# Attention and a mixture of experts in one kernel: gate logits out of the attention product, and the first group's expert choice ahead of its second statistics

**Trace summary.** The page is one execution under the profiler, slowest core; times in us unless marked ns, Lnnn a source line. Parts: engine busy times, 40 slices in busy tenths (PEclk is TensorE's granted clock), DMA queues, the critical chain, the costliest instruction groups (busy, mean ns, idle before and its releaser), DMA issues.

```text
span 159.4 us, 4224 instructions
## 1 busy us (share of the span) xinstructions
PE 141.9 (89%) x1121; PEld 126.7 (80%) x1122; DVE 91.1 (57%) x405; ACT 55.8 (35%) x102; POOL 87.1 (55%) x138
## 2 busy tenths in 40 slices
PE   6889829999999998889899999999999999999820
PEld 6457829997589484779799999999999999995620
DVE  5379997627958871075465555555555555534263
ACT  3217435186865622022123333222222333323200
POOL 5533827505777777777557775545444445555000
PEclk9999995569999999999999999999999999999997
DMA  5999994000111233333321322222222222129366
GB/s 172 263 407 332 368 434 173 2 4 17 51 58 60 84 97 117 85 87 87 87 49 37 100 80 67 56 67 54 69 59 81 74 70 66 50 66 274 98 178 263
DMA packets 16734, 19.29 MB, mean 121 GB/s; under 512 B 2499, under 2 KB 13638, under 8 KB 16464
## 3 DMA queue, kind: packets, MB, share of 16 engines
q1 hardware_dynamic: 14448, 14.87, 30.2%
q0 software_dynamic: 2272, 4.27, 7.9%
HBM read 12.80 MB, written 6.78 MB: 123 GB/s over the span
## 4 chain that ended last, share of the span: by engine, by line
PE 56%; POOL 13%; DVE 11%; issue 6%; DMA 6%; ACT 3%; SPq 1%; DVEq 0%; POOLq 0%
PE bank L688 20%; PE bank L676 20%; POOL routed L444 12%; DMA acts_sb<-acts 4%; PE bank L670 2%; PE bank L620 2%; PE bank L501 2%; PE bank L608 2%; PE bank L574 2%; DVE stat L842 2%; ACT sent L756 2%; DMA xg<-routed 2%; PE bank L537 2%; DVE acc L954 2%; PE bank L474 1%
## 5 line engine op out<-in xcount | busy, mean ns | idle before, releaser
L813 ACT ACTIVATE hT<-bank 128x512 f32<-128x512 f32 x39 | 23.3, 597 | 57.0 <-PE bank L676 57.0
L688 PE MATMUL bank<-w_sb,hT 128*128 x312 | 41.5, 276 | 0.0
L676 PE MATMUL bank<-xgT,w_blk 128*128 128x128 f32 x312 | 41.3, 275 | 0.0
L444 POOL DMA_INDIRECT routed<-sent,place x32 | 31.9, 996 | 15.5 <-issue 8.5
L688 PEld LDWEIGHTS bank<-w_sb,hT 128*128 128x128 f32 x312 | 38.0, 192 | 0.4 <-issue 0.2
L676 PEld LDWEIGHTS bank<-xgT,w_blk 128*128 128x128 f32 x312 | 38.1, 192 | 0.0
L463 POOL DMA_INDIRECT picked<-y_sb,goes_to x24 | 23.6, 982 | 21.2 <-DVE y_sb L1052 20.9
L1052 DVE TENSOR_SCALAR y_sb<-bank,row_gate 128x128 f32<-128x128 f32 x24 | 8.4, 351 | 21.7 <-PE bank L688 21.7
L457 POOL DMA_INDIRECT picked<-y_early,goes_to x15 | 14.9, 996 | 7.0 <-issue 3.2
L620 PEld LDWEIGHTS bank<-w_sb,h_sb 128*128 128x128 f32 x128 | 14.7, 192 | 3.5 <-issue 2.0
L1039 DVE COPY w_blk<-w_sb 128x512 f32 x39 | 17.1, 438 | 0.1
(11 more groups left out here) (145 smaller groups left out, 160.6 us busy)
## 6 DMA issues: line engine op xcount, KB each, us to landing
w_sb<-w_cols SPq DMA_DIRECT2D x2, 2048.0 KB, 13.8
xg<-routed SPq DMA_DIRECT2D x39, 66.0 KB
acts_sb<-acts SPq DMA_DIRECT2D x4, 512.0 KB, 6.9
acts_sb<-picked SPq DMA_DIRECT2D x8, 256.0 KB, 4.7
acts_sb<-acts SPq DMA_DIRECT2D x4, 256.0 KB, 7.3
out_rows<-acc SPq DMA_DIRECT2D x4, 256.0 KB, 2.2
routed<-empty_row SPq DMA_DIRECT2D x15, 66.0 KB
w_sb<-w_cols SPq DMA_DIRECT2D x2, 256.0 KB, 7.7
```

What stands on the lines that cost most here:

```text
L444: G.indirect_dma_start(routed, bass.IndirectOffsetOnAxis(place[:, i, k:k + 1].bitcast(U32), 0), sent[:, i, k, :], None).then_inc(sent_high ...
L676: last = mm(ps_hT[u][:, c * P:(c + 1) * P], w1_blk[:, u, c * P:(c + 1) * P], xgT[:, u, :], start=True, stop=True)
L688: last = mm(ps_yb[u][:, 0:D], hT[:, u, c * P:(c + 1) * P], w2_sb[:, bass.ds(e, 1), c, :].rearrange("p a d -> p (a d)"), start=(c == 0), st ...
L813: A(hT[:, u, :], ps_hT[u][:], ACT.Silu).then_inc(hT_done, 1)
```

**Starting point.**

| | before |
|---|---|
| median of 3 runs (lowest to highest) | 160.23 us (159.89 to 163.51) |
| the profiled execution's own time | 161.14 us |
| its span in the profile | 159.4 us |
| TensorE matmul busy | 141.9 us (89%), mean granted clock 0.962 |
| VectorE busy | 91.1 us (57%) |
| ScalarE busy | 55.8 us (35%) |
| GpSimd busy | 87.1 us (55%) |
| chain that ended last | TensorE 56%, GpSimd 13%, VectorE 11%, issue 6%, DMA 6% |
| granted TensorE clock, 28 to 40 us | 0.73 |
| 32 dispatch scatters, median time of one | 958 ns |

**Reference program.**

```python
# x, ctx: 32 x 64 x 128 (2048 tokens of 128), float32; 8 experts + 1 shared, hidden 512
xn = layernorm(x)
q, k, v = xn @ w_q, ctx @ w_k, ctx @ w_v
a = softmax(causal(q @ k.T / sqrt(128)))           # in each sequence of 64
x = x + a @ v
xf = layernorm(x)                                  # 2048 x 128
shared = silu(xf @ shared_w1.T) @ shared_w2.T
top2, idx = top_k(xf @ gate_w.T, 2)                # two of 8 experts for each token
gates[token, idx] = softmax(top2)
selected = sum over e of gates[:, e] * (silu(xf @ w1[e].T) @ w2[e].T)
out = x + shared + selected
```

**Modification.** The value weights gain eight columns, the product of the value projection and the centred gate weights, and each value tile gains a column of ones, so that one attention product gives the output, its part of the logits and the sum of the probabilities. The part of `x` comes from a product of its own (`gate_x`). VectorE scales and adds the two (`logits_of`); the transposes of `x2`, the gate product behind them and the row sums on GpSimd are gone. Inverse roots of the first statistics, and of the first group's second, are one power on GpSimd in place of Newton steps. The first group's `choose` stands ahead of its `statistics2`. The scatters go in another order (`HIGH_AHEAD`), all four quads of the shared expert stand before the blocks, the filler products (`keep_busy(8)` and `(3)`) are gone, and the PSUM banks are dealt out anew.

```diff
+THIRDS = ((0, 3), (3, 6), (6, 8))
+HIGH_AHEAD = 3
...
+        W_EARLY, W_ALL = 2 * D, w_small.shape[1]
+        EXT = D + NE + 1
+        w_sb = sb("w_sb", [P, W_ALL + NE])
+        wq_sb, wk_sb, wvT_sb = (w_sb[:, k * D:(k + 1) * D] for k in range(3))
         gw_sb = w_sb[:, 3 * D:3 * D + NE]
+        wv_ext = w_sb[:, 3 * D + NE:4 * D + 2 * NE]
+        wv_gw = w_sb[:, W_ALL:W_ALL + NE]
...
+        def o_tile(i, c0, c1):
+            return wide_ps[:, i // 3, (i % 3) * EXT + c0:(i % 3) * EXT + c1]
+        def o_part(j0, j1, n, c0, c1):
+            return wide_ps[:, j0:j1, 0:n * EXT].rearrange("p j (i e) -> p j i e", e=EXT)[:, :, :, c0:c1]
+        ps_t, ps_pT = (banks[0], banks[4]), (banks[0], banks[4])
+        ps_x2nT = ps_pT
+        ps_s, ps_small, ps_route = (banks[1], banks[2]), banks[2], banks[3]
+        ps_v = (wide_ps[:, 0, :], wide_ps[:, 1, :], wide_ps[:, 2, :], banks[1][:], banks[2][:], banks[1][:])
+        ps_up, ps_y = (banks[1], banks[2]), (wide_ps[:, 0, :], wide_ps[:, 1, :])
+        ps_xg, ps_hT = banks[0], (banks[1], banks[2], banks[4])
+        ps_yb = tuple(wide_ps[:, k, :] for k in range(3))
+        RANKS = TILES * NE
+        ps_count = wide_ps[:, 2, :]
...
+                    if q == 0:
+                        sp.dma_start(w_sb[:, W_EARLY:W_ALL], w_small[:, W_EARLY:W_ALL]).then_inc(ld_w2, 16)
...
+            def inverse_root(dst, var):
+                link(G.tensor_scalar(var_eps[:], var, EPS, None, ALU.add))
+                return G.tensor_tensor(dst, var_eps[:], minus_half[:], ALU.pow)
+            for g in range(GROUPS):
+                tiles = slice(g * GT, (g + 1) * GT)
+                pool.wait_ge(var1_known, g + 1)
+                inverse_root(rstd1[:, tiles], mv1[:, tiles, 1]).then_inc(norm1_known, 1)
+                pool.wait_ge(norm1_known, g + 1)
...
+            def send(i, k):
+                g = i // GT
                 pool.wait_ge(placed, g + 1)
-                for k in range(2):
-                    if k:
-                        pool.wait_ge(copied, g + 1)
-                    for i in range(g * GT, (g + 1) * GT):
-                        if not k:
-                            pool.wait_ge(x2n_done, i + 1)
-                        G.indirect_dma_start(routed, bass.IndirectOffsetOnAxis(place[:, i, k:k + 1].bitcast(U32), 0),
-                                             sent[:, i, k, :], None).then_inc(sent_high if k else sent_low, 16)
-                        if k and i == (GROUPS - 1) * GT + 2:
-                            pool.wait_ge(sent_low, 16 * TILES)
-                            G.memset(mark_only[:], 0.0).then_inc(rows_ready, 1)
-                            pool.wait_ge(rows_ready, 2)
+                if k:
+                    pool.wait_ge(copied, g + 1)
+                else:
+                    pool.wait_ge(x2n_done, i + 1)
+                G.indirect_dma_start(routed, bass.IndirectOffsetOnAxis(place[:, i, k:k + 1].bitcast(U32), 0),
+                                     sent[:, i, k, :], None).then_inc(sent_high if k else sent_low, 16)
+            for i in range(GT):
+                send(i, 0)
+            for i in range(HIGH_AHEAD):
+                send(i, 1)
+            for i in range(GT, TILES):
+                send(i, 0)
+            for i in range(HIGH_AHEAD, TILES):
+                send(i, 1)
+                if i == 2 * HIGH_AHEAD - 1:
+                    pool.wait_ge(sent_low, 16 * TILES)
+                    G.memset(mark_only[:], 0.0).then_inc(rows_ready, 1)
+                    pool.wait_ge(rows_ready, 2)
...
+                for i in range(i0, i1):
+                    at = (i - i0) * (EXT - 1)
+                    last = mm(ps_v[g * 3 + j][:, at:at + EXT - 1], c_cols(i * P, P), wv_ext, start=True, stop=True)
...
+            def weigh_values():
+                pe.wait_ge(gw_done, 1)
+                mm(ps_small[:, D + NE:D + 2 * NE], wvT_sb, gw_c[:], start=True, stop=True).then_inc(vg_psum, 1)
+            def gate_x(q):
+                pe.wait_ge(ld_x[q], 16)
+                if q == 0:
+                    pe.wait_ge(gw_done, 1)
+                for i in range(q * QT, (q + 1) * QT):
+                    last = mm(ps_route[:, i * NE:(i + 1) * NE], acts_sb[:, q, 0, (i % QT) * P:(i % QT + 1) * P],
+                              gw_c[:], start=True, stop=True)
+                last.then_inc(xg_known, 1)
...
+                for j, (i0, i1) in enumerate(THIRDS):
+                    pe.wait_ge(pT_done, QG * g + (i1 - 1) // QT + 1)
+                    pe.wait_ge(v_sbuf, 3 * g + j + 1)
                     if g:
-                        pe.wait_ge(x2_done, QG * (g - 1) + q + 1)
-                    for i in range(q * QT, (q + 1) * QT):
-                        last = mm(ps_o[q][:, (i % QT) * D:(i % QT + 1) * D], pT[:, i, :], v_sb[:, g * GT + i, :],
-                                  start=True, stop=True)
+                        pe.wait_ge(x2_done, 3 * (g - 1) + j + 1)
+                    for i in range(i0, i1):
+                        last = mm(o_tile(i, 0, EXT), pT[:, i, :], v_sb[:, g * GT + i, :], start=True, stop=True)
                     last.then_inc(o_psum, 1)
...
                 elif q == 0:
-                    pe.wait_ge(x2_done, QUADS)
+                    pe.wait_ge(x2_done, 3 * GROUPS)
+                    pe.wait_ge(o_read, GROUPS)
...
             keep_busy(1)
+            weigh_gates()
             project_t(0)
+            gate_x(0)
             project_t(1)
-            pe.wait_ge(consts_done, 1)
-            mm(ps_o[0][:, 0:NE], centre[:], gw_sb, start=True, stop=True).then_inc(gw_psum, 1)
+            weigh_values()
+            gate_x(1)
             score(0)
             project_t(2)
             project_t(3)
-            project_v(0)
+            project_v(0, 0)
             score(1)
             transpose_probs(0)
-            project_v(1)
+            project_v(0, 1)
+            project_v(0, 2)
             attend(0)
+            gate_x(2)
+            gate_x(3)
             transpose_probs(1)
-            transpose_x2(0)
-            gate(0)
-            project_v(2)
-            project_v(3)
+            for j in range(3):
+                project_v(1, j)
             attend(1)
             rank(0)
-            keep_busy(8)
             transpose_x2n(0, 0)
-            keep_busy(3)
             up(0, 0, 2)
             transpose_x2n(0, 1)
             up(0, 2, HC)
-            transpose_x2(1)
             up(1, 0, 2)
-            gate(1)
             down(0)
+            up(1, 2, HC)
+            down(1)
+            transpose_x2n(1, 0)
+            transpose_x2n(1, 1)
+            up(2, 0, 2)
             rank(1)
             count()
-            up(1, 2, HC)
-            transpose_x2n(1, 0)
-            transpose_x2n(1, 1)
-            for q in range(2, QUADS - 1):
-                up(q, 0, 2)
-                down(q - 1)
-                up(q, 2, HC)
-            down(QUADS - 2)
+            up(2, 2, HC)
+            up(3, 0, 2)
+            down(2)
+            up(3, 2, HC)
+            down(3)
...
-                    pe.wait_ge(acc_done, QUADS - 1)
+                    pe.wait_ge(acc_done, QUADS)
...
-            up(QUADS - 1, 0, HC)
-            pe.wait_ge(yb_ready, BLOCKS)
-            down(QUADS - 1)
...
+            normalise(0, 0)
             gate_turn(0)
-            normalise(0, 0)
             evacuate_x2nT(0, 0)
             normalise(0, 1)
             hidden(0, 0, 2)
             evacuate_x2nT(0, 1)
             hidden(0, 2, HC)
-            evacuate_x2T(1)
+            hidden(1, 0, HC)
             normalise(1, 0)
             normalise(1, 1)
-            gate_turn(1)
-            hidden(1, 0, HC)
             evacuate_x2nT(1, 0)
             evacuate_x2nT(1, 1)
-            hidden(2, 0, HC)
+            hidden(2, 0, 2)
+            gate_turn(1)
+            hidden(2, 2, HC)
+            hidden(3, 0, HC)
...
+                for j, (i0, i1) in enumerate(THIRDS):
+                    dve.wait_ge(o_psum, 3 * g + j + 1)
+                    link(V.reciprocal(rsum[:, i0:i1], o_part(j, j + 1, i1 - i0, EXT - 1, EXT)[:, 0, :, 0]))
+                    for i in range(i0, i1):
+                        last = V.scalar_tensor_tensor(x2[:, g * GT + i, :], o_tile(i, 0, D), rsum[:, i:i + 1],
+                                                      x_tile(g * GT + i), ALU.mult, ALU.add)
...
+            def logits_of(g):
+                for j0, j1, n in ((0, 2, 3), (2, 3, 2)):
+                    i0, i1 = j0 * 3, j0 * 3 + (j1 - j0) * n
+                    last = V.tensor_tensor(
+                        logits[:, i0:i1, :].rearrange("p (j i) e -> p j i e", i=n), o_part(j0, j1, n, D, D + NE),
+                        rsum[:, i0:i1].rearrange("p (j i) -> p j i", i=n).unsqueeze(3).to_broadcast(
+                            [P, j1 - j0, n, NE]), ALU.mult)
+                last.then_inc(o_read, 1)
+                dve.wait_ge(o_read, g + 1)
+                dve.wait_ge(xg_known, QUADS)
```

(159 more changed lines are left out.)

80 lines of the change are left out of this document (23 added, 57 removed).

**Estimate beforehand.** From 37 to 77 us, TensorE's shared expert and GpSimd's successive scatters were taken to bind together; blocks ending 3 to 4 us later, less 2 to 3 us from the tail, gave 160.8 us, range 156 to 165.5 us.

**Outcome.** New time over old: 1.0463, so slower.

| | before | after |
|---|---|---|
| median time (lowest to highest), 4 runs each | 160.06 us (158.50 to 163.51) | 167.55 us (165.70 to 169.31) |
| ratio after to before, 95% interval | | 1.0463 (1.0317 to 1.061) |
| profiled execution: own time, span | 161.14, 159.4 us | 169.31, 167.4 us |
| TensorE matmul busy | 141.9 us (89%) | 136.8 us (82%) |
| VectorE, ScalarE, GpSimd busy | 91.1, 55.8, 87.1 us | 87.1, 54.6, 81.2 us |

What follows compares the result with a forecast made beforehand.

Steps and rivals of the forecast that it cites:

- The first scatter: GpSimd's first dispatch scatter: expected about 6 us earlier, near 31 us instead of 37.14 us, most of it not reaching the end.
- The second group's places: Second ranking stands behind two down projections, so these places were expected at 56 us instead of 52.26 us.
- about 8 us of the shared expert (its fourth quad): Shared expert's third down-and-up pair, 3.53 and 3.82 us with a 0.73 us pause, moves from the tail to before the blocks.
- when TensorE reaches the blocks: TensorE's arrival at the first real expert block: expected at 78 to 79 us instead of 77 us.
- the start of the shared expert: First down projection on TensorE waits until the second group's logits are read: an estimated 3 us idle.
- A stall that did not come: Ten high scatters instead of five follow the mark, so blocks that need all high rows may stall 2 to 3 us.
- The tail gave nothing back: Behind the blocks, without the shared pair: expected to give 2 to 3 us back, the result rows then setting its end.

**Why the prediction was wrong.**

The forecast was no change, 160.8 us in a range of 156 to 165.5 us; 167.55 us was measured.

**The main cause.** Two placements on TensorE keep the blocks from starting: the second group's ranking and its count of choices stand too late, and the shared expert's fourth quad stands ahead of the blocks. The fifth block, the first that needs real rows, began 8.0 us later (84.85 instead of 76.87 us), as much as the span grew. From the first product of the shared expert to the first block product took 29.8 us before and 43.8 us after. Moving the ranking and count back up, right behind the first down projection, cut it to 37.7 us, and moving the fourth quad back behind the blocks as well cut it to 29.8 us, that of the kernel before. These are stretches of one profiled execution each. The times say less: with the ranking and count alone moved the kernel took 165.58 us, not clear of noise; with the quad moved too, its executions took 157.79 to 164.66 us, all below the changed kernel's shortest of 165.70 us, but with a median of 163.06 us beside 159.26 us for the kernel before. How much of the time both moves give back stays open.

The account of the two profiles closes: 14.0 us for this stretch, less 5.1 us for its earlier start, less 0.9 us in the blocks (76.1 to 75.2 us), and nothing in the tail, is 8.0 us, the growth of the span from 159.4 to 167.4 us.

**Right.** The first scatter was expected near 31 us and came at 32.17 us instead of 37.14 us. The second group's places were expected at 56 us and came at 57 us. That about 8 us of the shared expert (its fourth quad) move to the front was right too: 7.9 us of the stretch hang on it once TensorE waits for neither the add nor the first load.

**The step that failed: when TensorE reaches the blocks.** The prediction added up TensorE's work ahead of the blocks and had the first real block at 78 to 79 us instead of 77 us. It came at 84.85 us, and at 77.31 us TensorE only began the first spare block, which it had begun at 68.39 us before. What the sum lacked is VectorE's order. The first shared add stood behind the second group's places and the block plan, those behind the ranking, and the third down projection could not begin until that add had emptied its bank. TensorE waited 3.85 us for it, and that projection then ran at a lowered clock, 5.30 us instead of 3.8 us. With the two adds alone moved ahead, the wait was gone, the stretch was 5.1 us shorter, and the kernel took 164.49 us, 1.0179 (1.0084 to 1.0275) of the kernel before, where the changed kernel has 1.0463 (1.0317 to 1.061). No more came of it, since the first block then waited 1.58 us for its load, which waits for stores of empty rows that need the count. The late ranking was seen in the prediction, but only as a delay of the scatters, not as a wait for TensorE itself.

**A term mis-sized: the start of the shared expert.** An idle time of 3 us was expected ahead of the first down projection, for the second group's logits; that wait did not come. In its place TensorE stood idle for 5.85 us ahead of the first transposes, waiting for the normalised rows, and ran at half clock behind it: the first half of the first quad's up projection took 3.75 us instead of 1.96 us. The first group's choice ahead of its statistics is part of that: with the statistics first the first scatter came 2.3 us and the up projection 3.6 us earlier, and the kernel took 165.65 us, not clear of noise. With filler products in that pause that half took 1.95 us, but the stretch up to the first block was only 1.2 us shorter.

**A stall that did not come.** Blocks that need all high rows were to stall 2 to 3 us. TensorE came to them so late that it waited 0.3 us for a load in all the blocks. With the ranking, the count and the fourth quad put back, and the blocks starting at 63.90 us, the stall came: 2.00 us for a load behind the mark of all 32 scatters.

**The tail gave nothing back.** 2 to 3 us were expected from the shared quad leaving it. The tail was 14.9 us with the quad and 14.9 us without, and 13.8 to 15.4 us in the runs that left the quad in front. Behind the last block, the last result rows wait for a buffer, are scattered (2.53 us), loaded again (4.59 us), added and stored, and this takes about as long as the quad did. The quad ran beside it and cost little there: the two runs that put it back have tails of 15.2 us.

The Trainium skill, in "Perfetto Trace Analysis", section "Optimization Strategy", advises to find the gaps on the engine that is to be made faster, and for each the semaphore it waits on and the instruction that sets it. This case's trace agrees: the gap of 3.85 us on TensorE leads to a VectorE add and from there to the ranking on TensorE itself, where the busy share, 82% after and 89% before, does not name the cause.

**What to carry to other kernels.**

Work that runs beside a tail of about its own length costs little there, and its full length when it is moved ahead of the stage that sets the end: here 7.9 us. When an operation is moved in one engine's order, follow what queues behind it on the other engines: here a ranking and count of about 1 us came 4.8 us later, while VectorE had finished the choice they work on 6.4 us earlier (44.5 instead of 50.9 us). VectorE and GpSimd stood idle for 11.4 us each, and the delay came back to TensorE as a wait for an add that had nothing to do with it. If two causes hide each other, take both away in one run; the adds, the quad and the ranking, each moved alone, won 4.6 to 6.1 us of the stretch's 14 us, because the other cause, or a wait behind it, took its place.

**What the runs showed of the hardware.**

The same products near the start ran at either rate in different executions, with no edit near them. The eight small gate products of the second quad took 1.04 us in the changed kernel, where the granted clock was 1.00, 2.4 GHz, and 1.85 us in the run with the ranking early, where TensorE had waited 0.89 us for the transfer of the small weights before them and the clock had fallen towards the half level, 1.2 GHz. Windows of that run (stretch in us, its length, busy us of TensorE, its weight loads, VectorE, ScalarE and GpSimd with counts, granted clock, DMA share, GB/s):

```profile
8.00:12.00 4.00, 4.00 (x15) 2.71 (x14) 2.19 (x15) 0.67 (x2) 1.92 (x2) 0.52 1.02 393
12.00:16.00 4.00, 4.00 (x37) 2.75 (x37) 1.73 (x3) 0.31 (x1) 0.00 (x0) 0.62 1.25 309
```

In the run with twenty filler products the same products also took 1.85 us, yet the window records the full clock (a line of its timeline, then one of its windows):

```profile
11.46 1.85 PE L532 MATMUL bank<-gw_c,acts_sb 128*128 128x8 f32 x8
```

```profile
10.00:14.00 4.00, 4.00 (x19) 2.73 (x19) 1.31 (x9) 0.67 (x2) 1.92 (x2) 1.00 1.05 375
```

So a recorded clock of 1.00 does not prove the full rate; the duration of a known product does. The Trainium skill, in "TensorE: Matmul & The Clock Gate", section "Seeing it yourself", warns that recorded clock events have been seen to be unreliable on trn2; this pair of lines agrees with it. In these two runs the first `up` came 5.3 us (with the fillers) and 3.7 us (with the ranking early) later than in the changed kernel. This may be one reason why the times of a single edit spread by several us; the executions without a profile don't show it.

The power on GpSimd that replaces the Newton steps took 1.67 us for 128x8 elements, where a product of that size there took 0.20 us and the addition of a constant 0.24 to 0.31 us.
